# Splitting the bias row of the token rows behind the third chunk of the first normalized image pair, and not in the setup

## The chip, the cores and the metric

The kernel runs on one core of a Trainium2 chip. The metric is the device time of one execution in microseconds. In the text PE is TensorE (matmul), DVE is VectorE, ACT is ScalarE, POOL is GpSimd and SP is SyncE.

## The reference, cut to what matters

A block of 32 images of 64 channels and 56 x 56 pixels is normalized over its channels and goes through two binarized convolutions with a batch norm and a PReLU each. Its 100,352 pixels then are tokens of 64 numbers, which go through a layer norm and a mixture of eight experts with a capacity.

```
x = x + conv_ref(ln_c(x), ...)     # sign(x + move) * sign(w): 3x3, bn, + x, rprelu; then 1x1, bn, + , rprelu
t = to_tokens(x)                   # (32, 3136, 64)
t = t + ffn_ref(ln_t(t), ...)
x = from_tokens(t, x)

def rprelu(x, move, slope, bias):
    y = x + c(move)
    y = jnp.where(y > 0, y, c(slope) * y)
    return y + c(bias)             # the bias of the second one is what the change is about

def ffn_ref(h, ...):
    logits = x @ gate_w + gate_b   # from the normalized tokens
    idx = argmax(softmax(logits)); pos = cumsum(one_hot) - 1; kept = pos < C
    ybuf = relu(buf @ w1 + b1) @ w2 + b2
    return nan_to_num(ybuf[idx, pos] * (prob * kept))
```

## The kernel before

Two images make a pair, with two times 64 channels on the 128 partitions; there are 16 pairs, each in seven chunks of eight image rows (448 columns). The image stage is a software pipeline over the pairs. In one pass (`one_pass`, seven chunks, written once for every engine) up to four pairs are at work: pair `cen` is centered over its channels and squared, `nor` and `norm` get their reciprocal deviation, `con` goes through the two convolutions and becomes token rows, and `rou` is routed to experts. The order on each engine is the order of the Python code, and semaphores between the engines set the times. There is no scheduler.

The first pass (`run(-2)`) centers pair 0 alone, and the setup's products are put between its chunks: the parameters are transposed, the signs of the convolution weights too, and a product `bias_row()` (L692) leaves in PSUM bank 7 (`PRE`) the last bias of the images (column `CB`) times the matrix that centers a token and gives its gate logits (`row_weights`). The engines then wait for `s_const`. The second pass (`run(-1)`) centers pair 1 and normalizes pair 0; the convolutions begin in the third pass.

The chain of the second pass, by lines:

- VectorE reads the variance of pair 0 with L1227, behind the seventh matmul of L794; ScalarE makes a first reciprocal root of it (L900), and only behind that copies and squares the first chunk of pair 1 (L906, L908), since it works in order. VectorE then makes the last factor of the deviation with L1246 and L1260.
- TensorE centers a chunk (L697) once the chunk before it has been squared, adds up its variance (L794), and spreads the deviations of a chunk of pair 0 over the partitions (L745) once VectorE has multiplied the chunk before it.
- VectorE multiplies a chunk by its spread deviations (L1237, `s_xn`), and ScalarE takes its sign (L920). In a chunk ScalarE has the copy and the square first, the sign behind them.

The token rows of a chunk are made by TensorE in L764 and L768: L764 begins each group with the product of a matrix of ones and `biasrow`, three rows in bf16 whose sum is the product of bank 7, so that each token gets its share of the bias; L768 adds the transposed tokens. VectorE makes the three rows from bank 7 in L1070 to L1076: it clears `biasrow`, takes the high part as bf16, subtracts it, takes the middle part, subtracts that, and copies the three parts to the rows 0, 32 and 64 of `biasrow`, each three times side by side. Scratch for the parts are the first columns of four tiles that the routing uses later (`onehot`, `onenew`, `rowsel`, and `cand`, which is `logit`). Every one of these eight instructions waits for the one before it (`step`). At their end `s_br` is raised; TensorE waits for it once, ahead of the first L764 of pair 0.

The later stages (tokens by expert, and images put together again) aren't touched.

Of the kernel before, what the change touches and what calls it, by code (L numbers as in the profile page):

```python
# [14 lines left out]
def metaformer_kernel(nc, x, move1, w3, g1, be1, mu1, va1, pm1, ps1, pb1, move2, w_pw,  # L15
# [3 lines left out]
    ALU, ACT, AX = mybir.AluOpType, mybir.ActivationFunctionType, mybir.AxisListType  # L19
    ds = bass.ds  # L20

    IMAGES, C, H, W = x.shape
    E, _, F = w1.shape
    HW = H * W
    PAIRS = IMAGES // 2
# [13 lines left out]
    RGROUP = 3  # L39
    NG = -(-TILES // RGROUP)  # L40
    ME = 2 * E
    GW = P + 2 * E
# [37 lines left out]
    FILL_ROW, OPEN_ROW = 32, 64  # L80
    KROWS = OPEN_ROW + 1
# [28 lines left out]
    with ctx:  # L110
        def sb(name, shape, dt=fp32):
            return ctx.enter_context(nc.sbuf_tensor(name, shape, dt))

        def sem(name):
            return ctx.enter_context(nc.semaphore(name))
# [39 lines left out]
        onenew = sb("onenew", [P, TILES, GROUPS], bf16)  # L155
# [9 lines left out]
        cand = logit  # L165
        rowsel = sb("rowsel", [P, SLOTS, E])
        onehot = sb("onehot", [P, SLOTS, E], bf16)
# [33 lines left out]
        biasrow = sb("biasrow", [KROWS, RGROUP, GW], bf16)  # L201
# [22 lines left out]
        CEN, VARP, CONV, PW, SPREAD, PRE = bank[0], bank[1], bank[2:4], bank[4], bank[5], bank[7]  # L224
# [14 lines left out]
        s_setp = sem("setup_products")  # L239
# [25 lines left out]
        s_br = sem("bias_row_ready")  # L265
# [60 lines left out]
        def wait(eng, s, count):  # L326

            if isinstance(count, int) and count <= 0:
                return
            eng.wait_ge(s, count)  # L330
# [673 lines left out]
        def _(dve):  # L1004
            V = nc.vector
            n = [0]

            def step(ins):

                n[0] += 1  # L1010
                ins.then_inc(s_setstep, 1)
                dve.wait_ge(s_setstep, n[0])
# [49 lines left out]
                step(V.tensor_copy(WB[:, t0:t1, :], bk[:, 0:(t1 - t0) * P].rearrange("p (t m) -> p t m", m=P)))  # L1062
            V.memset(SSQ[:], 1.0).then_inc(s_const, 1)

            def part16(t):
                return t[0:KROWS].rearrange("p a b -> p (a b)")[:, 0:GW]
            high, middle = part16(onehot), part16(onenew)
            rest, low = part16(rowsel), part16(cand)
            dve.wait_ge(s_setp, 5)
            step(V.memset(biasrow[:], 0.0))  # L1070
            step(V.tensor_copy(high, PRE[0:KROWS, 0:GW]))
            step(V.tensor_tensor(rest, PRE[0:KROWS, 0:GW], high, ALU.subtract))
            step(V.tensor_copy(middle, rest))
            step(V.tensor_tensor(low, rest, middle, ALU.subtract))
            for r, piece in ((0, high), (FILL_ROW, middle), (OPEN_ROW, low)):
                step(V.tensor_copy(biasrow[r:r + 1], piece[r:r + 1].unsqueeze(1).to_broadcast([1, RGROUP, GW])))  # L1076
            dve.sem_inc(s_br, 1)

            over = lambda ap, m: ap.unsqueeze(1).to_broadcast([P, SLOTS, m])
            spread = lambda ap: ap.unsqueeze(2).to_broadcast([P, SLOTS, E])  # L1080
            images = lambda ap: ap.rearrange("p (h k) -> p k h", h=2)
# [130 lines left out]
            def scale_rows(p, i):  # L1212

                k = slice(i * TILES // SLICES, (i + 1) * TILES // SLICES)
                n = k.stop - k.start
                both = units(p)[:, k, 0:2, 0:C]
                V.tensor_tensor(both, both, images(rst[:])[:, k].unsqueeze(3).to_broadcast([P, n, 2, C]),
                                ALU.mult).then_inc(s_sl, 1)

            def one_pass(cen, nor, con, rou, old):  # L1220
                for c in range(NCH):
                    late, j = (con, c - 1) if c else (rou, NCH - 1)
                    norm, jn = (nor, c - 1) if c else (con, NCH - 1)
                    first = nor and c == 0
                    if first:
                        wait(dve, s_vp, (nor.n + 1) * NCH)
                        V.tensor_scalar(VAR1[:, :], VARP[0:2 * NCH, 0:CW], EPS_C, None, ALU.add).then_inc(s_v1, 1)  # L1227
                    if con:
                        dve.wait_ge(s_cv, con.n * NCH + c + 1)
                        z = Z[:, con.z(c * CW)]  # L1230
                        V.scalar_tensor_tensor(out=z, in0=CONV[(con.odd + c) % 2][:, 0:CW], scalar=col(S_), in1=z,  # L1231
                                               op0=ALU.mult, op1=ALU.add).then_inc(s_z1, 1)
                    if norm:
                        dve.wait_ge(s_bc, norm.n * NCH + jn + 1)
                        dve.wait_ge(s_xc, norm.n * NCH + jn + 1)
                        z = Z[:, norm.z(jn * CW)]
                        V.tensor_tensor(z, z, SPREAD[:, 0:CW], ALU.mult).then_inc(s_xn, 1)  # L1237
                    if old and c == 0:
                        route(old, 14)
                    if rou and c >= 2:  # L1240
                        route(rou, {2: 0, 3: 2, 4: 5, 5: 8, 6: 11}[c])
                    if rou and c == 5:
                        scale_rows(rou, 4)
                    if first:
                        wait(dve, s_nw, nor.n * 2 + 1)
                        V.tensor_tensor(RB1[:, :], RB1[:, :], VAR1[:, :], ALU.mult).then_inc(s_nw, 1)  # L1246
                    if late:
                        dve.wait_ge(s_pw, late.n * NCH + j + 1)
                        z = Z[:, late.z(j * CW)]
                        V.scalar_tensor_tensor(out=z, in0=PW[:, 0:CW], scalar=col(S_ + 1), in1=z,  # L1250
                                               op0=ALU.mult, op1=ALU.add).then_inc(s_z2, 1)
                    if con:
                        dve.wait_ge(s_n1, con.n * NCH + c + 1)
                        z = Z[:, con.z(c * CW)]
                        V.scalar_tensor_tensor(out=z, in0=N1[:, c % 2, :], scalar=col(OM1), in1=z,
                                               op0=ALU.mult, op1=ALU.add).then_inc(s_q1, 1)
                    if first:
                        wait(dve, s_nw, nor.n * 2 + 2)
                        wait(dve, s_bc, nor.n * NCH)
                        V.scalar_tensor_tensor(out=RSTD1[:, :], in0=RB1[:, :], scalar=-3.0, in1=RA1[:, :],  # L1260
                                               op0=ALU.add, op1=ALU.mult).then_inc(s_r1, 1)
                    if old and c == 0:
                        route(old, 15)
                    if rou and c >= 3:
                        route(rou, {3: 3, 4: 6, 5: 9, 6: 12}[c])
                    if rou and c == 4:
                        scale_rows(rou, 1)
                    if late:
                        dve.wait_ge(s_n2, late.n * NCH + j + 1)
                        z = Z[:, late.z(j * CW)]  # L1270
                        V.scalar_tensor_tensor(out=z, in0=N2[:, j % 2, :], scalar=col(OMS), in1=z,  # L1271
                                               op0=ALU.mult, op1=ALU.add).then_inc(s_q2, 1)
                    if old and c == 0:
                        route(old, 16)
                    if rou and c >= 2:
                        route(rou, {2: 1, 3: 4, 4: 7, 5: 10, 6: 13}[c])
                    if rou and c in (3, 4):
                        scale_rows(rou, 0 if c == 3 else 2)
                    if rou and c == 4:
                        scale_rows(rou, 3)  # L1280
            software_pipeline(dve, one_pass)
            for c in (14, 15, 16):
                route(Pair(PAIRS - 1, (PAIRS - 1) % 2), c)
# [84 lines left out]
```

## Time and profile before

| | us |
|---|---|
| median of 3 runs | 1802.32 |
| the runs | 1801.11, 1802.32, 1811.1 |
| the profiled execution | 1805.56 |
| its span, first to last instruction | 1803.6 |
| mean granted clock of TensorE | 0.921 |
| busy: PE, DVE, ACT, POOL | 1558.0, 1467.3, 1236.8, 1052.6 |

### The profile page before, as it was taken

To read this page: it belongs to the slowest core of one execution; us is meant where nothing else is said; L and a number is where in the kernel's file an instruction comes from. 1 tells how busy PE (TensorE), PEld (TensorE's weight loads), DVE (VectorE), ACT (ScalarE), POOL (GpSimd) and SP (SyncE) were. 2 spreads that over 40 slices of the span, in tenths; PEclk is the share of its full clock that TensorE was granted. 3 is DMA by queue.
4 is the path that set the end of the run, shared out by engine and by line. 5 is a ranking of instruction groups with operands and counts; after the bars stand their busy time and mean duration, and the time that the engine had idled before them with its cause. 6 is when DMAs were issued, how large, how long until landed. Compare 5 with 4: busy or idle time off the path is not lost.

```text
span 1803.6 us, 39937 instructions
## 1 busy us (share of the span) xinstructions
PE 1558.0 (86%) x10341; PEld 838.7 (47%) x10341; DVE 1467.3 (81%) x3641; ACT 1236.8 (69%) x4066; POOL 1052.6 (58%) x1052
## 2 busy tenths in 40 slices
PE   6998989888888898887740599999999999999994
PEld 1344434334343344443330355556666666666662
DVE  3588888888888888978882388889999999999995
ACT  4788786777777878777640377777676666776661
POOL 3115666666577666676667266666556565666662
PEclk8999988989998999987765799999999999999996
DMA  9446868676476773554422777788999999999995
GB/s 239 84 106 131 179 153 173 150 165 158 116 163 153 131 152 122 119 121 108 118 77 79 233 199 195 199 235 243 299 281 299 296 321 296 302 309 288 298 303 206
DMA packets 302219, 351.75 MB, mean 195 GB/s; under 512 B 48453, under 2 KB 252453, under 8 KB 295941
## 3 DMA queue, kind: packets, MB, share of 16 engines
q1 hardware_dynamic: 260644, 264.23, 55.6%
q0 software_dynamic: 41120, 85.81, 15.8%
q14 instruction: 101, 0.82, 0.1%
q8 instruction: 34, 0.56, 0.1%
q10 hardware_dynamic: 320, 0.33, 0.1%
HBM read 179.70 MB, written 180.01 MB: 199 GB/s over the span
## 4 chain that ended last, share of the span: by engine, by line
PE 49%; DVE 19%; issue 13%; POOL 8%; ACT 5%; DMA 4%; SPq 1%; POOLq 0%; ACTq 0%; DVEq 0%
PE bank L826 11%; PE bank L836 10%; PE bank L817 6%; POOL pairs_by_group L492 5%; PE bank L735 5%; PE bank L844 4%; PE bank L697 3%; PE bank L794 3%; DVE ROWS L1323 3%; DMA pairs_by_group<-ROWS,idx 2%; POOL X L486 2%; PE bank L745 2%; PE bank L768 2%; ACT SQR L960 1%; DVE X L1294 1%
## 5 line engine op out<-in xcount | busy, mean ns | idle before, releaser
L492 POOL DMA_INDIRECT pairs_by_group<-ROWS,idx x400 | 436.3, 1091 | 119.5 <-issue 113.2
L524 POOL DMA_INDIRECT results_by_pair<-X,PAIRNO x310 | 307.8, 993 | 220.6 <-PE bank L817 128.6
L980 ACT ACTIVATE X<-bank,X 128x256 f32<-128x256 f32 x693 | 283.7, 472 | 59.9 <-PE bank L826 59.9
L486 POOL TENSOR_TENSOR X<-Z,X 128x448 f32 (+1 forms) x112 | 140.2, 1252 | 268.6 <-DVE Z L1271 251.8
L826 PE MATMUL bank<-X 64*128 64x256 f32 x1848 | 263.4, 403 | 9.6 <-DVE X L1294 5.6
L836 PE MATMUL bank<-X 128*64 128x256 f32 x1848 | 250.4, 392 | 1.0 <-DVE X L1294 1.0
L735 PE MATMUL bank<-S,WB 128*128 128x448 bf16 x1008 | 231.6, 378 | 0.0
L973 ACT ACTIVATE X<-bank 128x256 f32<-128x256 f32 x231 | 88.8, 384 | 197.6 <-PE bank L817 196.7
L524 POOL DMA_INDIRECT results_by_pair<-S,PAIRNO x152 | 153.3, 1008 | 97.0 <-PE bank L817 70.2
L817 PE MATMUL bank<-ident,X 128*64 128x128 f32 x1848 | 153.3, 287 | 58.6 <-DMA X<-weights_by_group 58.1
L826 PEld LDWEIGHTS bank<-X 64*128 64x128 f32 x1848 | 163.1, 187 | 59.8 <-issue 46.3
L960 ACT ACTIVATE SQR<-bank 128x64 f32<-128x64 f32 (+1 forms) x800 | 168.8, 259 | 0.0
L960 ACT ACTIVATION_READ_ACCUMULATOR SQR<-bank 128x1 f32 (+1 forms) x800 | 167.1, 245 | 0.0
L735 PEld LDWEIGHTS bank<-S,WB 128*128 128x128 bf16 x1008 | 95.6, 102 | 152.6 <-issue 72.6
L836 PEld LDWEIGHTS bank<-X 128*64 128x64 f32 x1848 | 112.1, 136 | 110.8 <-issue 77.5
L1294 DVE TENSOR_SCALAR X<-bank,X 128x256 f32<-128x256 f32 x231 | 110.4, 478 | 60.7 <-PE bank L826 60.2
L697 PE MATMUL bank<-X,row_weights 128*128 (+1 forms) x224 | 126.7, 653 | 32.4 <-ACT SQ L908 23.6
L817 PEld LDWEIGHTS bank<-ident,X 128*64 128x64 f32 x1848 | 97.2, 137 | 95.3 <-DMA X<-weights_by_group 59.1
L764 PE MATMUL bank<-biasrow,ones 65*128 65x432 bf16 x144 | 51.6, 358 | 98.7 <-POOL X L486 50.3
L768 PE MATMUL bank<-row_weights,X 128*128 128x144 f32 x800 | 134.7, 308 | 0.0
L917 ACT ACTIVATE N<-Z,cst 128x448 f32 (+1 forms) x112 | 76.7, 685 | 84.1 <-DVE Z L1231 83.6
L768 PEld LDWEIGHTS bank<-row_weights,X 128*128 128x128 f32 x800 | 128.9, 209 | 5.1 <-issue 0.2
(213 smaller groups left out, 3045.9 us busy)
## 6 DMA issues: line engine op xcount, KB each, us to landing
X<-weights_by_group SPq DMA_DIRECT2D x231, 258.5 KB
X<-pairs_by_group SPq DMA_DIRECT2D x231, 134.0 KB
pairs_by_group<-PAD SPq DMA_DIRECT2D x15, 1742.0 KB
X<-in_x_dram SPq DMA_DIRECT2D x16, 1568.0 KB, 8.0
block_output<-X SPq DMA_DIRECT2D x112, 224.0 KB, 4.5
ROWS<-block_output SPq DMA_DIRECT2D x16, 1568.0 KB
Z<-results_by_pair SPq DMA_DIRECT2D x16, 1568.0 KB, 9.9
out_dram<-ROWS SPq DMA_DIRECT2D x16, 1568.0 KB
```

Of the source, the lines that this page charges most:

```text
L486: pool.tensor_tensor(X2[:, j * CW:(j + 1) * CW], Z[:, p.z(j * CW)], X[:, p.x(j * CW, CW)], ALU.add).then_inc(s_x2, 1)
L492: pool.indirect_dma_start(rows, bass.IndirectOffsetOnAxis(ap=idx[0:m, p.odd, k:k + 1], axis=0), ROWS[0:m, p.odd, k, :], None).then_inc(s_s ...
L524: pool.indirect_dma_start(done, bass.IndirectOffsetOnAxis(ap=PAIRNO[:, u, j:j + 1], axis=0), RES[u][:, j, :], None,).then_inc(s_back[u], 16)
L697: mm(centered(c, alone)[:, 0:CW], center[:, :], X[:, cen.x(c * CW, CW)], start=True, stop=True).then_inc(s_cen, 1)
L735: last = mm(CONV[(con.odd + c) % 2][:, 0:CW], WB[:, t, :], S1[:, con.odd, c * CHUNK_ROWS + dy:(c + 1) * CHUNK_ROWS + dy, dx:dx + W], start ...
L768: last = mm(ROWP[g][:, at:at + GW], X2[:, k * P:(k + 1) * P], row_weights[:, :], start=False, stop=k == group_tiles[g][-1])
L817: last = mm(PT[h * C:h * C + C, d * P:(d + 1) * P], RTH[:, u, d, h, 0:C], ident[:, :], start=True, stop=True)
L826: mm(hidden(q), WR[b, ring, q // 2 * P:(q // 2 + 1) * P], XT[b, ring % 2, :], start=True, stop=True).then_inc(s_h, 1)
L836: last = mm(YT[h * C:h * C + C, 0:SUPER], WR[:, b, at:at + C], HB[:, b % 2, q, :], start=q < 2, stop=q >= HC - 2)
L960: last = A(SQR[0:m, (odd * NG + g) % 2, i, h * C:h * C + C], src[0:m, i, h * C:h * C + C], ACT.Square, accum_out=SSQ[0:m, odd, k:k + 1])
L980: last = A(HB[:, ring % 2, q, :], hidden(q), ACT.Relu, bias=WR[:, ring, at:at + 1])
L1294: V.tensor_scalar(HB[:, ring % 2, q, :], hidden(q), WR[:, ring, at:at + 1], 0.0, ALU.add, ALU.max).then_inc(s_hb, 1)
```

## The change

VectorE's part of the bias row is taken out of the setup, where it stood ahead of the pipeline's second pass, and made a function that `one_pass` calls at the end of chunk 2 (the third chunk) of the pass in which a pair is normalized and none is convolved yet. There is one such pass, `run(-1)`. The instructions, their operands and their waits are the same.

```
-            dve.wait_ge(s_setp, 5)
-            step(V.memset(biasrow[:], 0.0))
-            step(V.tensor_copy(high, PRE[0:KROWS, 0:GW]))
-            step(V.tensor_tensor(rest, PRE[0:KROWS, 0:GW], high, ALU.subtract))
-            step(V.tensor_copy(middle, rest))
-            step(V.tensor_tensor(low, rest, middle, ALU.subtract))
-            for r, piece in ((0, high), (FILL_ROW, middle), (OPEN_ROW, low)):
-                step(V.tensor_copy(biasrow[r:r + 1], piece[r:r + 1].unsqueeze(1).to_broadcast([1, RGROUP, GW])))
-            dve.sem_inc(s_br, 1)
...
+            def bias_rows():
...
+                dve.wait_ge(s_setp, 5)
+                step(V.memset(biasrow[:], 0.0))
...
+                dve.sem_inc(s_br, 1)
...
                     if old and c == 0:
                         route(old, 16)
+                    if norm and not con and c == 2:
+                        bias_rows()
```

On VectorE, at the end of the setup, the order before was this (SSQ is the last tile that the setup fills, VAR the variance that L1227 reads; lines are those of the kernel before):

```order
L1063 MEMSET SSQ 128x100
L1070 MEMSET biasrow 65x216
L1071 CAST onehot<-bank 65x144
L1072 TENSOR_TENSOR rowsel<-bank,onehot 65x144
L1073 CAST onenew<-rowsel 65x144
L1074 TENSOR_TENSOR logit<-rowsel,onenew 65x144
L1076 COPY biasrow<-onehot 1x432
L1076 COPY biasrow<-onenew 1x432
L1076 CAST biasrow<-logit 1x432
L1227 TENSOR_SCALAR VAR<-bank 14x448
```

And this is the same place of the changed kernel, whose lines from the functions on stand two further (L1229 for L1227):

```order
L1063 MEMSET SSQ 128x100
L1229 TENSOR_SCALAR VAR<-bank 14x448
L1248 TENSOR_TENSOR RB<-RB,VAR 14x448
L1262 SCALAR_TENSOR_TENSOR RSTD<-RB,RA 14x448
L1239 TENSOR_TENSOR Z<-Z,bank 128x448 x2
```

The eight instructions between the last fill of the setup and the read of the variance are gone from here.

Still on VectorE, behind the last factor of the deviation (RSTD), the multiplies of the second pass (Z) stood together before:

```order
L1246 TENSOR_TENSOR RB<-RB,VAR 14x448
L1260 SCALAR_TENSOR_TENSOR RSTD<-RB,RA 14x448
L1237 TENSOR_TENSOR Z<-Z,bank 128x448 x6
L1227 TENSOR_SCALAR VAR<-bank 14x448
L1231 SCALAR_TENSOR_TENSOR Z<-bank,cst,Z 128x448
```

In the changed kernel the same stretch begins with the first two multiplies:

```order
L1239 TENSOR_TENSOR Z<-Z,bank 128x448 x2
L1213 MEMSET biasrow 65x216
L1214 CAST onehot<-bank 65x144
L1215 TENSOR_TENSOR rowsel<-bank,onehot 65x144
L1216 CAST onenew<-rowsel 65x144
L1217 TENSOR_TENSOR logit<-rowsel,onenew 65x144
L1219 COPY biasrow<-onehot 1x432
L1219 COPY biasrow<-onenew 1x432
L1219 CAST biasrow<-logit 1x432
L1239 TENSOR_TENSOR Z<-Z,bank 128x448 x4
L1229 TENSOR_SCALAR VAR<-bank 14x448
```

The eight now stand between the second and the third of the six multiplies of the pass. The rows of TensorE, ScalarE, GpSimd and SyncE are the same in both kernels.

## Rows read from the trace of the kernel before

**Rows 1.** The page: the chain that ended last, by engine.

```profile
PE 49%; DVE 19%; issue 13%; POOL 8%; ACT 5%; DMA 4%; SPq 1%; POOLq 0%; ACTq 0%; DVEq 0%
```

**Rows 2.** Chain of waits, 0 to 120 us: start, length, what ran.

```profile
28.25 0.31 DVE onehot L1071
...
31.07 0.62 DVE VAR L1227
31.78 0.57 ACT RA L900
...
32.78 0.43 ACT SQ L908
33.26 1.86 PE bank L697 x2
```

**Rows 3.** Timeline of VectorE: start, length, operation, wait ahead of it in brackets.

```profile
27.97 0.24 DVE L1070 MEMSET biasrow<- 65x216 uint32 x1
...
30.33 0.59 DVE L1076 CAST biasrow<-logit 1x432 bf16<-1x432 f32 x1
...
34.35 0.61 DVE L1260 SCALAR_TENSOR_TENSOR RSTD<-RB,RA 14x448 f32<-14x448 f32 x1
...
42.81 0.62 DVE L1237 TENSOR_TENSOR Z<-Z,bank 128x448 f32<-128x448 f32 x1 [3.65 <-PE bank L745]
45.56 0.62 DVE L1237 TENSOR_TENSOR Z<-Z,bank 128x448 f32<-128x448 f32 x1 [2.13 <-PE bank L745]
```

**Rows 4.** Timeline of TensorE from the setup to the first read of biasrow.

```profile
26.68 1.82 PE L794 MATMUL bank<-SQ,pick_var 128*14 128x448 f32 x4
28.43 1.02 PE L697 MATMUL bank<-X,row_weights 128*128 128x448 f32 x2
33.26 1.86 PE L697 MATMUL bank<-X,row_weights 128*128 128x448 f32 x2 [3.81 <-ACT SQ L908]
...
41.76 1.01 PE L745 MATMUL bank<-RSTD,pick_bc 14*128 14x448 f32 x2
...
45.45 1.02 PE L697 MATMUL bank<-X,row_weights 128*128 128x448 f32 x2
46.40 0.92 PE L794 MATMUL bank<-SQ,pick_var 128*14 128x448 f32 x2
47.26 1.01 PE L745 MATMUL bank<-RSTD,pick_bc 14*128 14x448 f32 x2
48.20 1.02 PE L697 MATMUL bank<-X,row_weights 128*128 128x448 f32 x2
...
67.62 0.35 PE L764 MATMUL bank<-biasrow,ones 65*128 65x432 bf16 x1
```

**Rows 5.** Timeline of ScalarE, third sign and fifth chunk of the second pair.

```profile
46.22 0.67 ACT L920 ACTIVATE S<-Z,par 128x448 bf16<-128x448 f32 x1 [1.22 <-DVE Z L1237]
46.79 0.52 ACT L906 ACTIVATE Z<-bank 128x448 f32<-128x448 f32 x1
47.22 0.53 ACT L908 ACTIVATE SQ<-bank 128x448 f32<-128x448 f32 x1
```

**Rows 6.** Timeline of TensorE, two holes of 1.34 us in the image stage.

```profile
154.16 0.47 PE L764 MATMUL bank<-biasrow,ones 65*128 65x432 bf16 x1 [1.34 <-POOL X L486]
...
209.33 0.36 PE L764 MATMUL bank<-biasrow,ones 65*128 65x432 bf16 x1 [1.34 <-POOL X L486]
```

**Rows 7.** Stretches: length, busy time (instructions) of each engine, TensorE's granted clock, DMA.

```profile
core 0: us, PE busy (x) PEld busy (x) DVE busy (x) ACT busy (x) POOL busy (x), PEclk, DMA share, GB/s
33.26:41.76 8.50, 8.50 (x10) 1.75 (x10) 1.85 (x3) 3.04 (x6) 0.00 (x0) 0.51 1.28 170
41.76:55.41 13.65, 13.65 (x32) 3.58 (x32) 3.72 (x6) 6.91 (x14) 0.00 (x0) 1.00 1.31 171
154.16:157.60 3.44, 3.44 (x12) 2.62 (x12) 3.21 (x8) 3.13 (x8) 2.19 (x2) 0.52 0.82 231
209.33:213.00 3.67, 3.67 (x18) 1.96 (x19) 3.44 (x8) 3.36 (x10) 2.14 (x3) 1.00 0.85 251
```

More of the change, by code:

```diff
@@ L1063, in _ @@
             V.memset(SSQ[:], 1.0).then_inc(s_const, 1)
[L1065 to L1068, printed above, removed]
-            dve.wait_ge(s_setp, 5)
-            step(V.memset(biasrow[:], 0.0))
-            step(V.tensor_copy(high, PRE[0:KROWS, 0:GW]))
-            step(V.tensor_tensor(rest, PRE[0:KROWS, 0:GW], high, ALU.subtract))
-            step(V.tensor_copy(middle, rest))
-            step(V.tensor_tensor(low, rest, middle, ALU.subtract))
-            for r, piece in ((0, high), (FILL_ROW, middle), (OPEN_ROW, low)):
-                step(V.tensor_copy(biasrow[r:r + 1], piece[r:r + 1].unsqueeze(1).to_broadcast([1, RGROUP, GW])))
-            dve.sem_inc(s_br, 1)
             over = lambda ap, m: ap.unsqueeze(1).to_broadcast([P, SLOTS, m])
@@ L1218, in scale_rows, with part16 @@
                                 ALU.mult).then_inc(s_sl, 1)
+            def bias_rows():
+                def part16(t):
+                    return t[0:KROWS].rearrange("p a b -> p (a b)")[:, 0:GW]
+                high, middle = part16(onehot), part16(onenew)
+                rest, low = part16(rowsel), part16(cand)
+                dve.wait_ge(s_setp, 5)
+                step(V.memset(biasrow[:], 0.0))
+                step(V.tensor_copy(high, PRE[0:KROWS, 0:GW]))
+                step(V.tensor_tensor(rest, PRE[0:KROWS, 0:GW], high, ALU.subtract))
+                step(V.tensor_copy(middle, rest))
+                step(V.tensor_tensor(low, rest, middle, ALU.subtract))
+                for r, piece in ((0, high), (FILL_ROW, middle), (OPEN_ROW, low)):
+                    step(V.tensor_copy(biasrow[r:r + 1], piece[r:r + 1].unsqueeze(1).to_broadcast([1, RGROUP, GW])))
+                dve.sem_inc(s_br, 1)
             def one_pass(cen, nor, con, rou, old):
```

## The prediction

> **What bounds the kernel now.** I read the page first: TensorE has about half of the chain that ended last, VectorE a fifth [rows 1]. That is a mean over stages and says nothing on a change of eight short instructions, so I read the chain of the first 120 us next, piece by piece. There the reader sees that the end is set neither by the load of the images nor by TensorE between 28 and 33 us, but by one engine after another: VectorE's bias steps, its read of the variance (L1227), ScalarE's reciprocal root and its square of the first chunk, and then TensorE's L697 at 33.26 [rows 2]. The timeline of VectorE gives the bias steps' length, that of TensorE the hole which they leave, 28.43 + 1.02 = 29.45 to 33.26, 3.81 us [rows 3, 4]. Last I read the granted clock by stretches, since the hole is followed by a slow one: 33.26 to 41.76 was granted 0.51 of full speed, that is nearly all of it the lower of the two levels, 1.2 GHz, and from 41.76 on 1.00, 2.4 GHz [rows 7].
>
> **What the change removes.** The bias steps begin at 27.97 and end at 30.33 + 0.59 = 30.92: 2.95 us for one fill, two casts, two subtractions and three broadcasts, each of which waits for the one before [rows 3]. L1227 begins at 31.07, 0.15 later [rows 2]. It needs VectorE, now free at 27.97, and the last variance matmul of the pair: the four records from 26.68 end at 26.68 + 1.82 = 28.50 [rows 4]. So what is late next is that matmul. From the end of the square (32.78 + 0.43 = 33.21) to the matmul that it released (33.26) are 0.05 us [rows 2]; with as much here L1227 begins at 28.55 and the chain behind it is 31.07 - 28.55 = 2.52 us earlier. Nothing else on it is late: the chunk which ScalarE copies and squares there is centered at 29.45, and ScalarE asks for it at 32.35 - 2.52 = 29.83 (where the reciprocal root ends, 31.78 + 0.57, less the shift) [rows 2, 4]. TensorE then goes on at 30.74 in place of 33.26, and its hole shrinks from 3.81 to 1.29 us. Bounds of this term: nothing, if something that I don't see were as late as the bias steps, and 31.07 - 27.97 = 3.10, if the variance matmul ended earlier. I take 2.52, since both ends of it are rows.
>
> **What it adds.** The same eight instructions stand now behind VectorE's second multiply by the spread deviations (L1237 of before, jn = 1). Nothing that they read is late: the product in PSUM is from the setup, and nothing uses the four scratch tiles yet. Their result is first read at 67.62 [rows 4], over 20 us later, so the wait for it costs nothing. What counts is who is queued behind them on VectorE: the third multiply. Before, the second ended at 42.81 + 0.62 = 43.43 and the third began at 45.56: a pause of 2.13 us [rows 3]. The steps take 2.95 and the 0.15 behind them 3.10, so the third multiply is 0.97 late. It has two waiters. TensorE's spread of the fourth chunk is due at 47.26; the late multiply ends at 45.56 + 0.97 + 0.62 = 47.15, so this wait is just met, by 0.1 us [rows 3, 4]. ScalarE takes the sign of the chunk, at 46.22, and copies and squares the next chunk only behind that, ending at 47.22 + 0.53 = 47.75 [rows 5]. These go 0.97 late, to 48.72, and TensorE's L697, which waits for the square, was due at 48.20 [rows 4]. With 0.05 for the release TensorE loses 48.77 - 48.20 = 0.57 us. It works without a hole there (45.45, 46.40, 47.26, 48.20 follow one another at the length of the matmuls [rows 4]), so nothing gives this back. Bounds: nothing, where the matmuls run at the lower clock and leave VectorE a longer pause, and 0.97 if there were no slack; not below nothing, since the same work is done. I take 0.57. No other queue is touched: the change moves no DMA, and on the other engines the order is the same.
>
> **The sum.** -2.52 + 0.57 = -1.95 us. The profiled execution took 1805.56 us (a span of 1803.6 and 1.96 around it), 3.24 above the median of the runs shown, 1802.32. It would become 1803.6, and the median 1800.4. Behind the fill all that I found is relative: the image stage goes pair by pair through waits among the engines, and the first store of a block waits for VectorE's and GpSimd's chunk and not for a time of its own. So I let the 2 us last to the end.
>
> **The clock, the term that I can't fix.** The hole of 3.81 us is followed by the lower clock; is one of 1.29 too? The trace has two holes of 1.34 us in the image stage, before L764 [rows 6]. Behind the one at 152.82 the granted clock was 0.52, behind the one at 207.99 it was 1.00 [rows 7]. So a hole of this size goes either way. I lean to the fall: in this part of the program TensorE then worked without a hole from 33.26 to 41.76 and was still granted 0.51 all the way [rows 4, 7]. Work of this kind does not bring the clock back soon, so I take it to hold the clock less well too.
>
> The Trainium skill ("TensorE: Matmul & The Clock Gate", section "HAM oscillation — how this bites in real kernels") warns of idle gaps of TensorE only above a length that 1.29 us does not come near. By that rule the clock would hold, and the time would be that of the first rival below, 1796.4; the hole at 152.82 speaks against it as a rule without exception.
>
> **The rivals.** First, the shorter hole keeps the clock up. Then the five groups of matmuls from 33.26 to 41.76, 8.50 us, take their lengths at the upper clock: 0.95 for L697 (45.45 to 46.40), 0.86 for L794 (46.40 to 47.26) and 0.94 for L745 (47.26 to 48.20) [rows 4], 2 x 0.95 + 2 x 0.86 + 0.94 = 4.56. That is 3.94 less; VectorE's last factor of the deviation, which L745 needs, would end at 34.35 + 0.61 - 2.52 = 32.44 [rows 3], before TensorE asks for it at 30.74 + 0.95 + 0.86 = 32.55. The sum is -1.95 - 3.94 = -5.9, and the median 1796.4. For it: one of the two holes of 1.34 us. Against: the other, and the clock's late return in the setup.
>
> Second, the 2 us are lost later: some wait further on that goes by an absolute time, a transfer begun at the start for one, takes them. The time would be 1802.3. For it: holes in the image stage end on ScalarE or GpSimd, as the two of rows 6, and there is much slack to fall into. Against: these engines are moved along with TensorE.
>
> Third, and on the other side, slower: the 0.57 us hole at 48.20 costs the clock. TensorE runs there on the same kinds of matmuls, and if this hole brings 1.2 GHz back, the matmuls from there on lose as much as they did before, 3.94 us. The sum is -1.95 + 3.94 = +2.0, the median 1804.3. It decides once the hole at L697 is long enough for a fall, of which the trace shows nothing at this length; against it: with the fall already at 31 us, TensorE is just risen when the bias steps come, and the steps lie in a stretch of full clock from 41.76 to 55.41 that had no hole [rows 7].
>
> That the change doesn't do what it says is no rival: in the order of instructions the eight rows do stand behind the second multiply, and TensorE's rows are as before.
>
> **How the numbers follow.** The forecast (fall of the clock, -2) has 0.42, the clock held (-5.9) 0.28, lost later (0) 0.14, slower by the clock (+2) 0.08; 0.08 are left for what I don't see, above all a different sequence of the clock's falls in the long image stage; the runs of the kernel before lie apart by up to 10 us (1801.11, 1802.32 and 1811.1). Predicted: 1800.4. The range holds both clock cases and the lost one, with some 1.5 us around the outer ones for the runs: 1795 to 1806; the forecast's own is 1799.2 (3.10 gained, nothing lost) to 1803.3 (nothing gained, 0.97 lost). What a measurement of this kernel can tell from no change is about 0.5%, 9 us. None of the cases comes to that; only the last 0.08 can, and I split it 0.05 faster, 0.03 slower, with 0.92 for the same.
>
> **What would show it.** In the profile after, L1227 (there L1229) begins near 28.5, and TensorE's hole behind the first L697 of the second pair is about 1.3 us. The bias rows stand between the second and third multiply, 0.9 to 1.0 us beyond its old pause, and a small hole is before the L697 of the sixth chunk. The granted clock in the 8 us behind the first hole tells the forecast from its rival: near 0.5, and the first matmul of the convolution (55.41 before) begins near 53.5; near 1.0, and it begins near 49.5. The prediction is wrong if L1227 is not moved, if the sixth chunk's L697 is more than 1 us late, or if that 2 us shift stands at the convolution and the end has not moved by it.

## The result, and the profile after

| | before | changed | ratio, 95% interval |
|---|---|---|---|
| first comparison, 12 runs each | 1801.27 (1792.46 to 1815.59) | 1788.89 (1783.0 to 1796.16) | 0.994, 0.9915 to 0.9966 |
| second comparison, 35 and 12 runs | 1801.47 (1792.55 to 1820.83) | 1795.28 (1789.1 to 1804.1) | 0.997, 0.9947 to 0.9993 |

The kernel became faster, by 12.4 us at the medians of the first comparison and by 6.2 at those of the second, where 1.9 were forecast; both intervals lie below 1. (The ratio is that of the whole comparison and not the quotient of the two medians.) The predicted range (1795 to 1806) does not hold the first median; the second, 1795.28, is just inside it. The profiled execution took 1788.05 us, with a span of 1786.1.

The timeline of VectorE in the changed kernel shows the three places of [rows 3]: the read of the variance, the last factor, and the second and third multiply with the bias steps between.

```profile
28.25 0.61 DVE L1229 TENSOR_SCALAR VAR<-bank 14x448 f32<-14x448 f32 x1 [0.46 <-PE bank L794]
...
31.53 0.61 DVE L1262 SCALAR_TENSOR_TENSOR RSTD<-RB,RA 14x448 f32<-14x448 f32 x1
...
36.04 0.62 DVE L1239 TENSOR_TENSOR Z<-Z,bank 128x448 f32<-128x448 f32 x1 [2.12 <-PE bank L745]
36.65 0.24 DVE L1213 MEMSET biasrow<- 65x216 uint32 x1
...
39.00 0.59 DVE L1219 CAST biasrow<-logit 1x432 bf16<-1x432 f32 x1
39.81 0.62 DVE L1239 TENSOR_TENSOR Z<-Z,bank 128x448 f32<-128x448 f32 x1 [0.21 <-DVE biasrow L1219]
```

L1229 waits no longer for the bias steps but for L794, as the arrow says. The steps fill 36.65 to 39.59, and the third multiply, whose pause had been 2.13 us, begins 39.81 - 36.66 = 3.15 us after the end of the second: 1.02 late. TensorE's timeline is to be set against [rows 4]:

```profile
28.14 1.02 PE L697 MATMUL bank<-X,row_weights 128*128 128x448 f32 x2
30.44 1.02 PE L697 MATMUL bank<-X,row_weights 128*128 128x448 f32 x2 [1.28 <-ACT SQ L908]
...
34.99 1.01 PE L745 MATMUL bank<-RSTD,pick_bc 14*128 14x448 f32 x2
...
40.49 1.01 PE L745 MATMUL bank<-RSTD,pick_bc 14*128 14x448 f32 x2
42.05 1.02 PE L697 MATMUL bank<-X,row_weights 128*128 128x448 f32 x2 [0.55 <-ACT SQ L908]
...
49.26 1.89 PE L735 MATMUL bank<-S,WB 128*128 128x448 bf16 x9
```

The first hole is 1.28 us in place of 3.81, the small one ahead of the sixth chunk's L697 is there, 0.55 us, and the first convolution (L735) begins at 49.26 in place of 55.41. The granted clock by stretches, to be set against [rows 7], shows the larger part of that:

```profile
core 0: us, PE busy (x) PEld busy (x) DVE busy (x) ACT busy (x) POOL busy (x), PEclk, DMA share, GB/s
29.16:30.44 1.28, 0.00 (x2) 0.00 (x1) 0.00 (x0) 1.28 (x4) 0.95 (x6) 1.00 1.23 249
30.44:34.99 4.55, 4.55 (x11) 1.10 (x11) 1.85 (x3) 2.43 (x6) 1.91 (x6) 1.00 1.27 203
34.99:49.26 14.27, 13.72 (x32) 3.58 (x32) 6.41 (x14) 7.51 (x16) 0.00 (x0) 1.00 1.25 215
```

The clock stayed at 1.00, 2.4 GHz, through both holes. The five groups of matmuls that had taken 8.50 us at 0.51 take 4.55 here, up to the L745 at 34.99. The chain of waits, to be set against [rows 2], now leads from L794 to the read of the variance; the bias steps are still on it, but later, and from them it goes by the multiply, the sign and the square to the L697 at 42.05:

```profile
26.47 1.76 PE bank L794 x4
28.25 0.62 DVE VAR L1229
28.96 0.58 ACT RA L900
...
30.44 1.02 PE bank L697 x2
...
39.00 0.60 DVE biasrow L1219
39.81 0.63 DVE Z L1239
40.47 0.67 ACT S L920
...
41.56 0.44 ACT SQ L908
42.05 1.02 PE bank L697 x2
```

### The profile page after: what moved, and what is told of

Read it like the earlier page. It is cut to its first block, busy times and chain, and to the rows that moved or that the text cites. A ratio compares the mean times of both kernels' runs of the same rounds, so it can differ in the third digit from the quotient of the medians.

```text
span 1786.1 us, 39937 instructions
## 1 busy us (share of the span) xinstructions
PE 1555.6 (87%) x10341; PEld 842.5 (47%) x10341; DVE 1466.2 (82%) x3641; ACT 1235.2 (69%) x4066; POOL 1051.2 (59%) x1052
## 4 chain that ended last, share of the span: by engine, by line
PE 48%; DVE 21%; issue 13%; POOL 8%; ACT 6%; DMA 2%; SPq 1%; ACTq 0%; POOLq 0%; DVEq 0%
PE bank L826 10%; PE bank L836 10%; PE bank L817 5%; POOL pairs_by_group L492 5%; PE bank L735 4%; PE bank L844 3%; DVE ROWS L1327 3%; PE bank L697 3%; PE bank L794 3%; POOL X L486 3%; PE bank L745 2%; PE bank L768 2%; DVE X L1298 1%; DVE N L1318 1%; ACT SQR L960 1%
## 5 line engine op out<-in xcount | busy, mean ns | idle before, releaser
L735 PE MATMUL bank<-S,WB 128*128 128x448 bf16 x1008 | 230.7, 377 | 0.0
L735 PEld LDWEIGHTS bank<-S,WB 128*128 128x128 bf16 x1008 | 95.5, 102 | 152.4 <-issue 70.5
L697 PE MATMUL bank<-X,row_weights 128*128 (+1 forms) x224 | 124.3, 642 | 26.8 <-ACT SQ L908 18.2
L768 PE MATMUL bank<-row_weights,X 128*128 128x144 f32 x800 | 139.4, 316 | 0.0
L768 PEld LDWEIGHTS bank<-row_weights,X 128*128 128x128 f32 x800 | 133.2, 215 | 4.9
```

The source lines that it names most:

```text
L697: mm(centered(c, alone)[:, 0:CW], center[:, :], X[:, cen.x(c * CW, CW)], start=True, stop=True).then_inc(s_cen, 1)
L735: last = mm(CONV[(con.odd + c) % 2][:, 0:CW], WB[:, t, :], S1[:, con.odd, c * CHUNK_ROWS + dy:(c + 1) * CHUNK_ROWS + dy, dx:dx + W], start ...
L768: last = mm(ROWP[g][:, at:at + GW], X2[:, k * P:(k + 1) * P], row_weights[:, :], start=False, stop=k == group_tiles[g][-1])
```

## The experiments

The kernel's setup does not end at the same time in each execution, so in all profiles I measure the fill of the pipeline from the first centering of the second pair (the L697 ahead of the hole) to the first convolution (the first L735). The restart is the L697 behind the hole. In the profile before, the fill is 55.41 - 28.43 = 26.98 us, in the changed kernel 49.26 - 28.14 = 21.12. The first four experiments share one comparison: the 35 runs of before, at 1801.47, are the same for each.

**moved_again**: the changed kernel, unedited.

> The changed kernel once more, for a second profile and more runs beside the kernel before. Theory F (the fill alone): the whole gain is the earlier start of the first convolution, 55.41 to 49.26 us in the two profiles, of which 2.5 is the chain, 3.9 the clock that does not fall, less 0.6 for the late chunk; so the time is 6 us under that of before, give or take 3. Theory M (more than the fill): something behind the fill gains too, systematically, as the first comparison of medians has it (-12.4 us); then it is 10 to 13 us under, and the image stage behind the first convolution is 6 to 8 us shorter than before again, as in the two profiles.

Measured: 1795.28, ratio 0.997 (0.9947 to 0.9993), which is -6.2 us, as theory F has it. The fill of its profile is 50.81 - 29.69 = 21.12 us, the same to the hundredth. But this profile's image stage, from the second read of the variance to the sixteenth, is not that of the first. The stretches are of the kernel before, of the changed kernel's first profile and of its second, in this order:

```profile
54.66:816.31 761.65, 673.98 (x3312) 308.77 (x3313) 640.25 (x1350) 596.41 (x2285) 452.09 (x397) 0.94 0.62 139
```

```profile
48.51:802.57 754.06, 673.20 (x3312) 311.19 (x3313) 639.03 (x1350) 595.92 (x2285) 449.69 (x397) 0.94 0.57 141
```

```profile
50.06:811.64 761.58, 673.84 (x3307) 309.93 (x3308) 641.24 (x1350) 595.28 (x2285) 449.25 (x397) 0.93 0.59 139
```

761.65, 754.06 and 761.58 us: the same kernel differs from itself by 7.5 us, and once it equals the kernel before. So the 7.6 us that its first profile won behind the fill are no gain of the change, and theory M in that form falls.

**warm_hole**: before, with three matmuls without use in the hole.

```
                     if cen:
+                        if norm_first and c == 0:
+                            for _k in range(3):
+                                mm(bank[6][:, 0:CW], center[:, :], X[:, cen.x(0, CW)], start=True, stop=True)
```

> The kernel before, with the bias row in the setup as it was, and three matmuls without use put into TensorE's hole at 29.45 to 33.26 us (0.95 us each). The chain on VectorE and ScalarE is not shortened. If the clock's fall is a term of its own (my first rival), TensorE restarts near 33.3 at the upper clock and the first convolution begins 3.9 us earlier, near 51.5; by theory F the time falls by 4 us. If the clock does not hang on the hole (the fall has another cause, or the slow matmuls were covered), nothing moves. Theory M, in the form that an earlier start or the clock in the fill brings the rest: 7 to 10 us under before.

The timeline of TensorE, the added matmuls, the restart and the first convolution (lines moved by up to four):

```profile
28.50 1.02 PE L697 MATMUL bank<-X,row_weights 128*128 128x448 f32 x2
29.36 2.42 PE L791 MATMUL bank<-X,row_weights 128*128 128x448 f32 x6
33.46 1.02 PE L697 MATMUL bank<-X,row_weights 128*128 128x448 f32 x2 [1.68 <-ACT SQ L912]
...
51.65 1.89 PE L736 MATMUL bank<-S,WB 128*128 128x448 bf16 x9
```

The restart is no earlier than before: 33.46 - 28.50 = 4.96 us behind the first centering, where it was 33.26 - 28.43 = 4.83. And yet the convolution begins at 51.65, as expected: the fill is 51.65 - 28.50 = 23.15, 3.83 less, and the matmul at the restart has 1.02 where it had 1.86. So the clock's fall is a term of its own and hangs on the hole; a hole of 1.68 us was left here, and behind it the clock was 1.00. The time is 1794.49, ratio 0.9969 (0.9946 to 0.9991). The -7.0 us at the medians are at the edge of the range of M, but the interval, -1.6 to -9.7 us, holds the 3.9 of one fall too.

**steps_twice**: the changed kernel with the steps in the setup too, ahead of the read of the variance, and without raising `s_br` there.

```
+            step(V.memset(biasrow[:], 0.0))
+            step(V.tensor_copy(high, PRE[0:KROWS, 0:GW]))
...
             over = lambda ap, m: ap.unsqueeze(1).to_broadcast([P, SLOTS, m])
```

> The changed kernel, with the eight bias steps done in the setup as well: the hole is back, the moved steps stay. By the hole (chain and clock) all of the gain goes: the first convolution begins at 55.4 to 56.0 us, and the time is that of before or up to 0.6 us over it. If instead a part of the gain comes from elsewhere (another order of the later program, another layout of VectorE's instructions), that part stays: 5 to 7 us under before.

1807.05, ratio 1.004 (1.0002 to 1.0078): all of the gain is gone, and at the medians the kernel is 5.6 us slower than before, where 0.6 at most were expected. The twelve runs fall into two groups, six from 1794.8 to 1803.4 and six from 1810.7 to 1820.7, and the profile shows what no profile so far had shown. Its timeline of TensorE, the restart and the first convolution:

```profile
29.75 1.02 PE L697 MATMUL bank<-X,row_weights 128*128 128x448 f32 x2
34.56 1.86 PE L697 MATMUL bank<-X,row_weights 128*128 128x448 f32 x2 [3.78 <-ACT SQ L908]
...
62.24 1.67 PE L794 MATMUL bank<-SQ,pick_var 128*14 128x448 f32 x2
...
68.89 1.32 PE L735 MATMUL bank<-S,WB 128*128 128x448 bf16 x3
```

The clock did not come back after 10 us. All matmuls from 34.56 on keep the lengths of 1.2 GHz, without a hole between them, and the first convolution begins at 68.89: a fill of 39.14 us.

**spread_steps**: the changed kernel with the eight steps behind the multiplies of the chunks 1 to 4, two each.

```
-                    if norm and not con and c == 2:
-                        bias_rows()
+                    if norm and not con and 1 <= c <= 4:
+                        bias_rows(c)          # 1: fill, high; 2: rest, middle; 3: low, row 0; 4: rows 32, 64, s_br
```

> The changed kernel with the eight steps spread over the chunks 1 to 4 of the same pass, two behind each multiply, so that none of VectorE's pauses of 2.1 us is overrun. By the sum the 0.55 us hole ahead of the sixth chunk's centering goes and the first convolution begins at 48.7 in place of 49.26; the time is 6.7 us under before by theory F, and not to be told from the changed kernel by its time. If the late third multiply cost nothing in the end, the first convolution stays at 49.3.

Its timeline of TensorE, the same three places:

```profile
28.22 1.02 PE L697 MATMUL bank<-X,row_weights 128*128 128x448 f32 x2
30.51 1.02 PE L697 MATMUL bank<-X,row_weights 128*128 128x448 f32 x2 [1.27 <-ACT SQ L908]
...
48.70 1.89 PE L735 MATMUL bank<-S,WB 128*128 128x448 bf16 x9
```

The fill is 48.70 - 28.22 = 20.48, 0.64 less than 21.12: that is what the late third multiply costs. The time is 1790.9, ratio 0.9948 (0.9923 to 0.9972), and as expected the interval overlaps that of the changed kernel.

**spread_held**: spread_steps with one matmul without use in the 1.28 us hole (the loop of warm_hole with `range(1)`). Its expectation brings in a new theory, S: behind the hole the low clock lasts a short time in some executions and a long one in others.

> The version that the experiments point to: the eight steps spread over the chunks 1 to 4 as in spread_steps, and one matmul without use in the 1.28 us hole. New theory S: behind a hole the clock falls in some executions for about 10 us (cost 4) and in others until the convolutions begin (steps_twice: 33.7 to 71.2 us, cost 16), so the runs with the hole fall into two groups and those without it don't. By S the hole of 0.3 us costs no run its clock: no run over 1800, a median like that of spread_steps (1791), a spread of at most 10 us. By theory F with one cost for a fall nothing changes against spread_steps but the single runs still scatter as widely as those of before.

1801.43 (1793.84 to 1804.8) beside 1809.18 (1801.38 to 1826.02) of before in the same comparison, ratio 0.994 (0.9909 to 0.9972). The bound of 1800 and the median of 1791 were missed, nine of the twelve runs lie above 1800: all of this comparison's times lie higher, those of before too, and only its ratio can be used. The runs spread over 11.0 us, where 10 at most were expected, those of before over 24.6. The hole that is left is 0.52 us and not 0.3. The fill is 50.22 - 29.73 = 20.49, as without the added matmul; the hole of 1.28 us cost the clock in none of the three profiles that have it (the changed kernel's two and spread_steps, there 1.27), so there was nothing to hold. By its ratio it is no better than spread_steps.

**before_look1 to before_look6, twice_look**: the kernel before six times more, and steps_twice once more, unedited, each for a profile.

> The kernel before once more, for its profile. Theory S: the first convolution begins either near 55 us (the clock falls near 31 and is back after about 10 us) or near 67 (it is back only with the convolutions), and the total goes with it: 1792 to 1804 in the first case, 12 us more in the second. Rival (chance in the image stage alone): the first convolution begins at 55 in every execution, and only the later falls of the clock differ.

> The same again: near 55 or near 67 us by theory S, always near 55 by the rival.

> steps_twice once more, for its profile. Theory S: six of its twelve runs were 1795 to 1803 and six 1811 to 1821, so the first convolution begins at 55 to 56 us or at 67 to 69 with about equal chance. Rival: near 68 again, the moved steps being the cause of the long fall (then the kernel before would never show one).

> The kernel before, a profile more. Three of its profiles show the first convolution at 55.4 to 55.8 us, one of steps_twice shows it at 68.9. Theory S: the kernel before has such an execution too, in about one of four by its times; in it the first convolution begins at 67 to 69 us, and its total is 10 to 16 us over that of the executions with 55. Rival: it has none, and its slower runs come from the image stage alone.

> The same: 55 or 67 to 69 us by theory S, always 55 by the rival.

> The same: 55 or 67 to 69 us by theory S, always 55 by the rival.

> The same: 55 or 67 to 69 us by theory S, always 55 by the rival.

| kernel | first L697 of the second pair | first L735 | fill | clock in the hole | time of this run |
|---|---|---|---|---|---|
| before | 28.43 | 55.41 | 26.98 | 0.76 | 1805.56 |
| before_look1 | 28.79 | 55.81 | 27.02 | 0.75 | 1802.93 |
| before_look2 | 28.31 | 55.42 | 27.11 | 0.77 | 1801.41 |
| before_look4 | 28.76 | 55.81 | 27.05 | 0.79 | 1791.16 |
| before_look3 | 29.71 | 68.89 | 39.18 | 0.92 | 1814.13 |
| before_look5 | 28.54 | 67.72 | 39.18 | 0.92 | 1813.34 |
| before_look6 | 29.59 | 66.77 | 37.18 | 0.90 | 1807.95 |
| steps_twice | 29.75 | 68.89 | 39.14 | 0.93 | 1810.7 |
| twice_look | 28.44 | 56.30 | 27.86 | 0.84 | 1807.08 |

Theory S holds: the kernel before has both kinds, four short and three long in seven profiles, and steps_twice one of each. The three long ones are all among before_look3 to before_look6, which ran on another chip than before_look1 and before_look2; but steps_twice had its long one on the chip of those two. The spread of the timed runs fits: 9.9 to 15.0 us in the five sets of runs of the kernels whose profiles keep the clock, 23.1 to 28.3 in the three of before, 25.9 in steps_twice. In before_look3, one of the long ones, the stretches read so (the hole, from the restart to the first convolution, its first matmuls, and behind them):

```profile
30.73:34.54 3.81, 0.00 (x1) 0.00 (x0) 1.99 (x5) 1.47 (x4) 2.16 (x12) 0.92 1.29 199
34.54:68.89 34.35, 34.35 (x41) 7.52 (x42) 5.56 (x9) 10.89 (x20) 0.00 (x0) 0.50 0.78 122
68.89:72.93 4.04, 4.04 (x13) 1.46 (x11) 0.68 (x1) 1.54 (x4) 0.00 (x0) 0.68 0.00 0
72.93:80.00 7.07, 7.07 (x25) 2.30 (x25) 5.20 (x9) 5.16 (x9) 0.00 (x0) 1.00 0.01 2
```

TensorE is busy in all of 34.35 us at 0.50 of the clock, and only in the 4 us that begin with the convolution does it rise (0.68, then 1.00). The times of single runs follow less cleanly, since the image stage adds its own spread: before_look4 has a short fall and 1791.16 with an image stage of 751.9 us, before_look1 one of 761.0 and 1802.93. Over the seven profiles of before the image stage is 751.9 to 761.8, 758.6 on average; over the five profiles with the clock held (after, moved_again, warm_hole, spread_steps, spread_held) it is 752.1 to 763.6, 757.5 on average. From the sixteenth read to the end of the span it is 982.4 to 987.3, 984.8 on average, against 983.5 to 987.1, 984.4 on average. Behind the fill no difference shows, though one of a microsecond or two would be hidden in this scatter. With theory S the surplus of warm_hole needs no theory M: against the mean of the seven fills of before, 31.96, its gain would be 31.96 - 23.15 = 8.8 us, against the short ones alone about 3.9. That steps_twice is slower than before at the medians would follow if long falls are more frequent in it; no run here settles that.

The column with the clock in the hole shows when in the hole it fell: 0.90 to 0.93 is a fall near its end, 0.75 to 0.84 one nearer to its middle. In stretches of 0.2 us the clock falls near 31.4 in before, 1.9 us ahead of the restart, and near 33.9 in before_look3, 0.6 us ahead of it. All four late falls are long, all five others short. The two go together in nine profiles, which does not yet show a cause: no run moved the fall within the hole. What sets its place stays open; the same program shows both.

## Why the prediction was wrong

- **What the change removes** was right: 2.52 us forecast; the restart stands 4.83 us behind the first centering before and 30.44 - 28.14 = 2.30 after, 2.53 less. Between warm_hole and spread_steps, which both keep the clock and have no late multiply, the fill differs by 23.15 - 20.48 = 2.67. The hole was to be 1.29 and is 1.28, and the matmul named as late next is what L1229 waits for.
- **What it adds** was right: 0.57 forecast, a hole of 0.55 and 0.64 in the fill (spread_steps). The lower bound of nothing, at the lower clock, is seen too: steps_twice with the long fall has the fill of before (39.14 and 39.18), with the short one 27.86, 0.75 to 0.88 more than the four short ones of before.
- **The clock** is the step that failed, in two ways. First, I leaned to the fall for a hole of 1.29 us, since this part of the program brings the clock back late; in three of three profiles with that hole it held. The two holes of [rows 6] were also too few: the trace of before has a third of 1.34 us, which ends at 353.01 and left the clock at 1.00 (lines below), and of the twelve holes of 1.0 to 1.34 us in its image stage only two were followed by a fall. The first rival, with 0.28, was what happened: -5.9 forecast, and 26.98 - 21.12 = 5.86 between the profile before and both of the changed kernel. Second, the price of the fall, 3.94, was read from the one execution at hand. warm_hole confirms it for such an execution (3.83), but it was taken for the kernel's. In three of seven profiles the fall cost 14 to 16 us (fills of 37.18 to 39.18, against 23.15). The mean fill over the seven is 223.70 / 7 = 31.96, and against 21.12 the change would win 10.8 us in place of 5.9. Over 1801 that is a ratio of 0.994: the first comparison's value, and just under the second's interval. So the share of long falls (3 of 7 here) is not well known, and how much of the first 12.4 us they made, and how much was scatter, is not shown.
- **Lost later** did not come about: both comparisons kept a gain, and behind the fill no loss shows. **Slower by the clock** did not either: the clock stayed at 1.00 through the 0.55 us hole, in the changed kernel, and also in twice_look, where it had fallen and just risen when the hole came (48.55 to 49.10, and 1.00 from there to the convolution).
- **The range** rested on the one fill that I had seen, with some room for the scatter of the runs. That the fill itself had two outcomes 10 to 12 us apart I did not see, though the runs shown, 1801.11, 1802.32 and 1811.1, gave room for it; it was among the 0.08 left for what I don't see.

The third hole of 1.34 us in the trace of before, in the timeline of TensorE and as a stretch:

```profile
353.01 0.35 PE L764 MATMUL bank<-biasrow,ones 65*128 65x432 bf16 x1 [1.34 <-POOL X L486]
```

```profile
353.01:356.50 3.49, 3.48 (x44) 2.43 (x44) 2.95 (x9) 2.58 (x8) 2.85 (x3) 1.00 0.43 79
```

## What to carry to other kernels

A hole of TensorE can cost its length and the clock behind it, and the second price must not be read from one execution: behind the same hole of 3.8 us the clock was back after some 8 us of work or only after about 30 or more. So a few microseconds of steps that nobody needs yet can be worth moving out of a chain that TensorE waits for, even into pauses that are a little too short for them: here the late multiply cost 0.64 us, the hole that went had cost 2.5 and the clock. Where single runs of a kernel fall into groups, profiles of several of them can show the place, as they did here. And before rows of a trace are taken for or against a case, all that are of its size are to be counted.

## What the runs showed of the hardware that was not expected

TensorE can be busy without a hole for over 30 us and be granted 1.2 GHz all the while (before_look3, 34.35 us at 0.50), on the same matmuls that keep 2.4 GHz once they have it (after, 34.99 to 49.26 at 1.00). What it did when the clock rose differs: in before_look3, before_look5 and steps_twice it had begun with the convolution's bf16 matmuls, in the four short falls of before it still ran the float32 ones, and so it did in before_look6, a long fall, where the last centering ahead of the convolution, at 65.92, already has the length of the upper clock (1.02). The Trainium skill ("TensorE: Matmul & The Clock Gate", section "What's actually happening") says that the throttled state is the default and that activity releases the throttle. The 34.35 us without a hole at 0.50 do not agree with this as it stands, and here the measurement decides.

Whether a hole costs the clock did not go by its length alone. In the image stage of before, two of the twelve holes of 1.0 to 1.34 us were followed by a fall, four of the eight of 1.4 to 1.8 us, and all seventeen of 1.9 us and more.
